# The order of one DMA queue in a four-layer attention kernel: batch 1's queries and keys, and the contexts of the batches

## The chip, the cores and the metric

The kernel runs on one core of a Trainium2 chip. The metric is the device time of one execution in microseconds (us), as the median of several runs.

## The reference

Eight sequences (B = 8) of 100 tokens and 512 channels attend to eight contexts of 361 rows. Four layers follow each other; the change lies in the first, a grouped-query cross-attention with 32 heads of 16 channels, 8 key/value heads, a mask, an output product, a residual and a layer norm:

```python
q = hidden_state @ Wq + bq
k = encoder_hidden_state @ Wk + bk
v = encoder_hidden_state @ Wv + bv
q = q.reshape(b, l, KVH, GROUPS, HD).transpose(0, 2, 3, 1, 4)
k = k.reshape(b, s, KVH, HD).transpose(0, 2, 1, 3)
v = v.reshape(b, s, KVH, HD).transpose(0, 2, 1, 3)
scores = jnp.einsum('bkgld,bksd->bkgls', q, k) * scale
scores = scores + encoder_attention_mask[:, :, None, :, :]
attn = jax.nn.softmax(scores, axis=-1)
out = jnp.einsum('bkgls,bksd->bkgld', attn, v)
out = out.transpose(0, 3, 1, 2, 4).reshape(b, l, H)
x = out @ Wo + bo + hidden_state
return layer_norm(x) * gamma + beta
```

The other three layers (a recurrent one, a plain attention, and one with two attentions and an MLP) take what this one leaves in `X`.

## The kernel before

`grouped_attention` (L195) is the attention of layer 0. Five engines run their own programs and meet at semaphores: PE multiplies, VectorE and ScalarE do the softmax, GpSimd prepares small operands, and SP (SyncE) issues every DMA transfer, one after the other, waiting in between where a transfer needs a semaphore. A transfer that SP has not reached is not issued, whatever else is ready.

The eight batches run in order. A batch has 25 tiles of 128 query rows (`TILES`); for each, PE makes scores in one of three banks (L656, the first tile of a batch at L651 to L653), VectorE masks them and takes the maximum (L550), ScalarE takes the exponential (L474), PE turns the tile (L594, five tiles behind), and the turned tiles are multiplied by the values (L606, L613). The batch's keys and values are made one batch ahead, between the score tiles: the keys of batch b+1 at tiles 1 to 4 of batch b (`make_keys`, L575), the values at tiles 13 to 18 (`make_values`, L584). Both read the context of batch b+1 from `ctx`, which has two buffers; `value_full` counts the batches whose values are made.

Scores need their operands stacked in a layout that only a transfer can make. So the queries of all batches are first made in three groups (batch 0; 1 to 3; 4 to 7), stored to DRAM (`store_queries`, L353) and read back per batch into `qs` by six loads (`stack_queries`, L308). Keys go the same way per batch: once VectorE has finished them (`k_done`, L493), two stores, a wait for their landing, and six loads into `ks` (`stack_keys`, L316). PE waits for `qs`, `ks` and GpSimd's `only` at a batch's first tile.

A batch leaves its unnormalised output and the sums of its softmax. SP stores the output in two halves and the sums beside it (`store_output`, L328), loads the sums in a packed form (`pack_sums`, L337), VectorE takes their reciprocal (`invert_sums`, L513, called at the 24th tile of the next batch), and SP stores that and, when it has landed, reads it back in eight wide loads (`widen_inverse`, L343); GpSimd scales the output with them (L422). Each mask is loaded one batch ahead (`load_mask`, L305).

For the end of the layer SP also loads `X` (the residual, 100 rows of 8 times 512 values) and the four tensors of `late` (output bias, output weight, gamma, beta). GpSimd adds the bias to `X` (L436) before it prepares `only` for batch 2 (L440).

SP's order in the middle of the layer is written out by hand: first the loads and stores up to batch 0 (L359 to L378), then `X`, the last store of queries and the late loads, then a loop over the batches. In round b of the loop, SP loads the mask of batch b+1, stacks its queries and keys, stores the output of batch b-1, packs its sums, loads the context of batch b+2, and widens the inverse of batch b-1. Round 0 only stacks batch 1 and loads context 2.

Of the kernel before, what the change touches and what calls it, by code (L numbers as in the profile page):

```python
# [12 lines left out]
B, L, C = 8, 100, 512  # L13
# [174 lines left out]
TILES = 1 + BLOCKS * KV0  # L188
# [6 lines left out]
def grouped_attention(nc, a, X, ident, columns, column, qh, ql, Wk, Wv, bv, heads_of, ctx, outT, late, last_out, queries, keys,  # L195
# [19 lines left out]
    with Scope(nc, "ga") as sc:  # L215
# [28 lines left out]
        query_out = [sc.sem(f"query_out{i}") for i in range(len(SPANS))]  # L244
# [56 lines left out]
        def _(sp):  # L301
            def load_context(b):
                sp.dma_start(ctx[:, b % 2], ctxT[b]).then_inc(ctx_in[b % 2], 16)

            def load_mask(b):  # L305
                sp.dma_start(maskb[:, b % 2], mask[b]).then_inc(mask_in[b % 2], 16)

            def stack_queries(b):  # L308
                for e in range(2):
                    for slot in range(SLOTS):  # L310
                        row = (e * SLOTS + slot) * D0
                        sp.dma_start(qs[row:row + D0, b % 2, :, e].bitcast(F32),
                                     queries[Q_PART[slot]].rearrange("(p e d) b n -> e d b p n", e=2, d=D0)[e, :, b]).then_inc(
                                         qs_in[b % 2], 16)

            def stack_keys(b):  # L316
                sp.wait_ge(k_done, b + 1)
                for part, k in enumerate((kh, kl)):
                    sp.dma_start(keys[b % 2, part], k[:, b % 2].bitcast(F32)).then_inc(keys_out[b % 2], 16)
                sp.wait_ge(keys_out[b % 2], 32 * (b // 2 + 1))  # L320
                for e in range(2):
                    for slot in range(SLOTS):
                        row = (e * SLOTS + slot) * D0
                        sp.dma_start(ks[row:row + D0, b % 2].bitcast(F32),
                                     keys[b % 2, K_PART[slot]].rearrange("(p e d) s -> e d p s", e=2, d=D0)[e]).then_inc(
                                         ks_in[b % 2], 16)

            def store_output(b, quad):  # L328
                sp.wait_ge(y_done, QUADS * b + quad + 1)
                for j in range(4):  # L330
                    row = (4 * quad + j) * D0
                    sp.dma_start(outT[row:row + D0, b].rearrange("d h l -> d (h l)"),
                                 y[32 * j:32 * j + D0, quad, :]).then_inc(y_out[quad], 16)
                if b + 1 < B:
                    sp.dma_start(row_sums[b, 4 * quad:4 * quad + 4, :], y[D0:P:32, quad, :]).then_inc(y_out[quad], 16)

            def pack_sums(b):  # L337
                for quad in range(QUADS):
                    sp.wait_ge(y_out[quad], 80 * (b + 1))
                sp.dma_start(packed[:, b % 2], row_sums[b].rearrange("g n -> (g n)").rearrange("(p k) -> p k", k=NS)).then_inc(  # L340
                    packed_in, 16)

            def widen_inverse(b):  # L343
                sp.wait_ge(inverse_done, b + 1)
                sp.dma_start(inverses[b].rearrange("g n -> (g n)").rearrange("(p k) -> p k", k=NS), inverse[:, b % 2]).then_inc(
                    inverse_out, 16)
                sp.wait_ge(inverse_out, 16 * (b + 1))
                if b >= 2:
                    sp.wait_ge(scaled, b - 1)
                for g in range(KV0):  # L350
                    sp.dma_start(wide[g * D0:(g + 1) * D0, b % 2], inverses[b, g:g + 1].broadcast_to([D0, HG * L])).then_inc(wide_in, 16)

            def store_queries(i):  # L353
                first, end = SPANS[i]
                sp.wait_ge(query_low, CC * (i + 1))
                for part, q in enumerate((qh, ql)):
                    sp.dma_start(queries[part, :, first:end, :], q[:, first:end].rearrange("p b c l -> p b (c l)").bitcast(F32)).then_inc(
                        query_out[i], 16)
# [17 lines left out]
            load_context(1)  # L376
            load_mask(1)
            store_queries(1)  # L378
            sp.dma_start(X, a["x"].rearrange("b l c -> l b c")).then_inc(X_in, 16)
            store_queries(2)  # L380
            for tile, source in late:
                sp.dma_start(tile, source).then_inc(late_in, 16)
            for i in (1, 2):
                sp.wait_ge(query_out[i], 32)
            sp.wait_ge(tails_kept, 4)
            for b in range(B):
                if b and b + 1 < B:
                    sp.wait_ge(masked_done, TILES * b)
                    load_mask(b + 1)
                if b + 1 < B:  # L390
                    if b:
                        sp.wait_ge(score_full, TILES * b)
                    stack_queries(b + 1)
                if b:
                    store_output(b - 1, 0)
                if b + 1 < B:
                    stack_keys(b + 1)
                if b:
                    store_output(b - 1, 1)
                    pack_sums(b - 1)  # L400
                if b + 2 < B:
                    sp.wait_ge(value_full, b + 2)
                    load_context(b + 2)
                if b:
                    widen_inverse(b - 1)
            store_output(B - 1, 0)
            store_output(B - 1, 1)
            sp.wait_ge(late_in, 16 * len(late))
# [2713 lines left out]
```

## Time and profile before

| | us |
|---|---|
| median of 3 runs | 2663.64 |
| lowest and highest | 2663.09, 2669.42 |
| the profiled execution | 2664.75 |
| its span, first to last instruction | 2663.0 |
| PE busy in the span | 2457.7 |
| layer 0's attention, until its last output is issued | about 270 |

The profiled execution is a single one; its own time stands 1.1 us above the median. The rows further down are from it, in us from the start of its span. Engines are named PE (matmul), DVE (VectorE), ACT (ScalarE), POOL (GpSimd) and SP; SP has no busy time of its own, so its timeline lists the transfers that it issues, and a pause between two of them is a wait. "[7.28 <-issue]" behind an instruction is the idle time of its engine ahead of it and what the profile holds for its end. A number behind "x" counts instructions that follow each other and are shown as one.

### The profile page before, as it was taken

The numbers are of one execution on the slowest core, as the hardware profiler recorded it, in microseconds if no ns is written. First come the engines' busy times: TensorE is split into PE (matmuls) and PEld (weight loads), VectorE is DVE, ScalarE is ACT, GpSimd is POOL, SyncE is SP. The second block draws the span as 40 slices with busy tenths as digits, with TensorE's granted clock in tenths as the row PEclk, the third lists the DMA queues.
The fourth block names the chain that finished last, engine by engine and source line by source line (L and its number), as shares of the span: only waits on it lengthen the run. The fifth ranks groups of instructions, "written<-read, shape, count | busy, mean of one in ns | idle before, by whom it ended". The sixth has DMA issues, their size and how long they took to land. (4 is left out here: it accounts for less than half of the span.)

```text
span 2663.0 us, 37768 instructions
## 1 busy us (share of the span) xinstructions
PE 2457.7 (92%) x13976; PEld 2162.7 (81%) x13976; DVE 1385.2 (52%) x2360; ACT 1151.1 (43%) x2473; POOL 753.3 (28%) x386
## 2 busy tenths in 40 slices
PE   7998689989999689899899999979999999999698
PEld 5675434479896457799899999979998999999698
DVE  4666631278885633233366665633334556664632
ACT  3786212233333432223476666622246666664320
POOL 1100322252220450442143342406204243431300
PEclk9999879999998799899999999999999999999799
DMA  7552253589994157434876665625287566663300
GB/s 234 131 135 67 84 211 113 135 249 237 240 234 154 67 179 241 143 137 158 298 238 211 202 208 177 196 86 184 107 298 254 189 205 215 218 198 110 115 16 25
DMA packets 237306, 459.14 MB, mean 172 GB/s; under 512 B 90588, under 2 KB 133620, under 8 KB 236356
## 3 DMA queue, kind: packets, MB, share of 16 engines
q1 hardware_dynamic: 237124, 456.73, 55.2%
q8 instruction: 112, 1.84, 0.3%
q14 instruction: 70, 0.57, 0.1%
HBM read 345.46 MB, written 119.37 MB: 175 GB/s over the span
## 5 line engine op out<-in xcount | busy, mean ns | idle before, releaser
L2007 PE MATMUL att_ring<-ca_pp,att_arena 128*128 128x400 f32 (+1 forms) x2304 | 431.3, 345 | 11.3 <-issue 9.0
L2007 PEld LDWEIGHTS att_ring<-ca_pp,att_arena 128*128 128x128 f32 (+1 forms) x2304 | 417.6, 189 | 18.1 <-issue 17.9
L2077 POOL TENSOR_TENSOR att_arena<-att_arena 128x1448 fp32r<-128x1448 f32 x64 | 212.3, 3317 | 611.7 <-ACT att_arena L2084 611.7
L2007 PE MATMUL att_ring<-att_arena,qk_wh 128*128 128x362 f32 x1024 | 256.4, 332 | 0.0
L2693 DVE TENSOR_TENSOR ca_yl<-att_ring,att_arena 128x400 fp32r<-128x400 f32 x256 | 146.6, 573 | 189.0 <-ACT att_arena L2651 189.0
L2007 PE MATMUL att_ring<-att_arena,qk_wl 128*128 128x362 f32 x512 | 173.2, 338 | 18.5 <-POOL att_arena L2264 18.2
L2007 PEld LDWEIGHTS att_ring<-att_arena,qk_wh 128*128 128x128 f32 x1024 | 185.5, 192 | 0.0
L2651 ACT ACTIVATE att_arena<-att_ring 128x400 fp32r<-128x400 f32 x256 | 128.8, 503 | 84.2 <-PE att_ring L2007 84.1
L2090 ACT ACTIVATE att_kstage<-att_score,att_shift 100x362 f32<-100x362 f32 x256 | 143.7, 562 | 43.4 <-DVE att_shift L2103 43.4
L1075 ACT ACTIVATE rec_stage<-rec_fbank,rec_columns 128x361 f32<-128x361 f32 x128 | 72.1, 563 | 197.3 <-PE rec_fbank L2007 196.6
L2007 PE MATMUL att_score<-att_arena 128*100 128x362 f32 x768 | 144.4, 338 | 0.0
L550 DVE CUSTOM_DVE_ANT_0 ga_masked<-ga_score,ga_maskb 128x361 f32<-128x361 f32 x200 | 103.4, 530 | 62.3 <-PE ga_score L656 52.3
L2007 PE MATMUL att_ring<-att_arena,ca_woh 128*128 128x400 f32 x512 | 135.0, 345 | 0.0
L2095 ACT ACTIVATE att_kstage<-att_kstage,att_share 100x362 f32<-100x362 f32 x256 | 132.2, 606 | 5.2 <-DVE att_share L2108 5.2
L2645 ACT ACTIVATE ca_pp<-att_ring 128x400 fp32r<-128x400 f32 (+1 forms) x192 | 83.0, 511 | 108.3 <-PE att_ring L2745 103.3
L2394 DVE TENSOR_SCALAR att_kstage<-att_ring,att_columns 128x361 f32<-128x361 f32 x64 | 37.9, 592 | 173.9 <-PE att_ring L2007 173.9
L2007 PEld LDWEIGHTS att_score<-att_arena 128*100 128x100 f32 x768 | 124.6, 169 | 1.1
L474 ACT ACTIVATE ga_probs<-ga_masked,ga_top 128x361 f32<-128x361 f32 x200 | 116.3, 595 | 15.5 <-DVE ga_top L550 15.3
L1161 DVE TENSOR_TENSOR_SCAN rec_work<-rec_wb,rec_work 128x1600 f32<-128x1600 f32 x32 | 117.8, 3682 | 2.6 <-DMA rec_wb<-kept_decay 2.6
L2101 DVE TENSOR_REDUCE att_top<-att_score 100x1 f32<-100x362 f32 x256 | 117.5, 521 | 1.2 <-PE att_score L2007 1.2
L2323 ACT ACTIVATE att_kstage<-att_ring,att_columns 128x361 f32<-128x361 f32 x64 | 36.1, 563 | 185.6 <-PE att_ring L2007 185.6
L2007 PEld LDWEIGHTS att_ring<-att_arena,qk_wl 128*128 128x128 f32 x512 | 98.3, 192 | 22.0 <-issue 11.8
(408 smaller groups left out, 5880.1 us busy)
## 6 DMA issues: line engine op xcount, KB each, us to landing
att_arena<-ctx_parts SPq DMA_DIRECT2D x64, 1024.0 KB, 5.9
att_arena<-keys SPq DMA_DIRECT2D x64, 724.0 KB, 5.2
att_arena<-ctx_parts SPq DMA_DIRECT2D x64, 420.0 KB, 7.0
queries<-att_arena SPq DMA_DIRECT2D x64, 400.0 KB, 6.7
att_arena<-queries SPq DMA_DIRECT2D x64, 400.0 KB, 4.0
keys<-rec_stage SPq DMA_DIRECT2D x32, 724.0 KB, 4.2
keys<-att_kstage SPq DMA_DIRECT2D x32, 724.0 KB, 3.2
l_arena<-kept_value SPq DMA_DIRECT2D x176, 100.0 KB, 5.7
```

Source lines behind the costliest of these rows:

```text
L474: nc.scalar.activation(probs[:, n % RP, 0:S], masked[:, n % RM, :], ACT.Exp, bias=top[:, n % RM:n % RM + 1], scale=-1.0).then_inc(exp_done, 1)
L550: nc.vector.tensor_tensor_reduce(masked[:, n % RM, :], score[n % RS][:, 0:S], maskb[:, b % 2, lb, :], -1.0, 3.0e38, ALU.add, ALU.min, top[ ...
L1075: nc.scalar.activation(stage[:, step % 2, h, 0:S], fbank[u % RING_F][:, 0:S], ACT.Identity, bias=column[:, i, group * G3 + h, 1:2]).then_i ...
L1161: nc.vector.tensor_tensor_scan(work[m % RING_W][:], wb[:, b % 2].rearrange("p j n -> p (j n)"), work[m % RING_W][:], 0.0, ALU.mult, ALU.ad ...
L2007: issued = nc.tensor.matmul(out, x, y, start=(first and k == 0), stop=(last and k == count - 1))
L2077: self.nc.gpsimd.tensor_tensor(self.kl[:, n % 2].bitcast(F32R), self.kl[:, n % 2], self.kh[:, n % 2].bitcast(F32), ALU.subtract).then_inc( ...
L2090: self.nc.scalar.activation(self.probs[:, n % 2, h, :], self.score[h][0:L, 0:SP], ACT.Exp, bias=self.shift[:, n % 2, h:h + 1], scale=float ...
L2095: self.nc.scalar.activation(self.probs[:, n % 2, h, :], self.probs[:, n % 2, h, :], ACT.Copy, scale=self.share[:, n % 2, h:h + 1]).then_in ...
L2101: self.nc.vector.reduce_max(self.top[:, n % 2, h:h + 1], self.score[h][0:L, 0:SP], AX_X).then_inc(self.top_done, 1)
L2645: nc.scalar.activation(pp[0:rows, i, 0, :], bank_of("turn", n, i)[0:rows, 0:G3 * L], ACT.Copy).then_inc(turn_high, 1)
L2651: nc.scalar.activation(yh[:, c, :, n % BH, :], bank_of("y", n, c)[:, 0:G3 * L].rearrange("p (h l) -> p h l", l=L), ACT.Copy).then_inc(y_hi ...
L2693: nc.vector.tensor_tensor(yl[:, c, :, n % BH, :], bank_of("y", n, c)[:, 0:G3 * L].rearrange("p (h l) -> p h l", l=L), yh[:, c, :, n % BH, ...
```

## The change

Only the order on SP's queue changes, with the waits that belong to it. The transfers are the same, and the other engines' programs are as before.

Ahead of the loop, the last group of queries is stored, and batch 1's queries and keys are stacked, before `X` is loaded. Behind `X` comes the load of context 2, which now waits for the values of batch 0 alone (`value_full` of 1), and then the late loads. Batch 1's stack of queries waits for the second group's store alone.

In the loop, which now starts at round 1, the context of batch b+2 is loaded at the head of round b, where it waits for the values of batch b, in place of behind the packed sums, where it waited for those of batch b+1.

```diff
             load_mask(1)
             store_queries(1)
+            store_queries(2)
+            sp.wait_ge(query_out[1], 32)
+            stack_queries(1)
+            stack_keys(1)
             sp.dma_start(X, a["x"].rearrange("b l c -> l b c")).then_inc(X_in, 16)
-            store_queries(2)
+            sp.wait_ge(value_full, 1)
+            load_context(2)
             for tile, source in late:
                 sp.dma_start(tile, source).then_inc(late_in, 16)
-            for i in (1, 2):
-                sp.wait_ge(query_out[i], 32)
+            sp.wait_ge(query_out[2], 32)
             sp.wait_ge(tails_kept, 4)
-            for b in range(B):
-                if b and b + 1 < B:
+            for b in range(1, B):
+                if b + 2 < B:
+                    sp.wait_ge(value_full, b + 1)
+                    load_context(b + 2)
+                if b + 1 < B:
                     sp.wait_ge(masked_done, TILES * b)
                     load_mask(b + 1)
-                if b + 1 < B:
-                    if b:
-                        sp.wait_ge(score_full, TILES * b)
+                    sp.wait_ge(score_full, TILES * b)
                     stack_queries(b + 1)
-                if b:
-                    store_output(b - 1, 0)
+                store_output(b - 1, 0)
                 if b + 1 < B:
                     stack_keys(b + 1)
-                if b:
-                    store_output(b - 1, 1)
-                    pack_sums(b - 1)
-                if b + 2 < B:
-                    sp.wait_ge(value_full, b + 2)
-                    load_context(b + 2)
-                if b:
-                    widen_inverse(b - 1)
+                store_output(b - 1, 1)
+                pack_sums(b - 1)
+                widen_inverse(b - 1)
```

Two places on SP's queue show it. The first is the stretch from the second store of queries to the loop. In the rows, `l_qh` and `l_outT` are the high and low parts of the queries, `ga_kh` and `ga_kl` those of the keys, `l_keys` and `l_queries` their places in DRAM, and square brackets name the semaphores waited for. Before:

```order
L357 DMA l_queries<-l_qh 128x1200 [waits ga_query_low]
L357 DMA l_queries<-l_outT 128x1200
L379 DMA state_X<-in_x 100x8x512
L357 DMA l_queries<-l_qh 128x1600 [waits ga_query_low]
L357 DMA l_queries<-l_outT 128x1600
L382 DMA l_bias<-in_L_bo 100x512
L382 DMA l_Wo<-in_L_Wo 128x4x512
L382 DMA l_gamma<-in_L_gamma 100x512
L382 DMA l_beta<-in_L_beta 100x512
L312 DMA ga_qs<-l_queries 16x4x400 [waits ga_tails_kept,ga_query_out2,ga_query_out1]
L312 DMA ga_qs<-l_queries 16x4x400 x5
L319 DMA l_keys<-ga_kh 128x362 [waits ga_k_done]
```

And now:

```order
L357 DMA l_queries<-l_qh 128x1600 [waits ga_query_low]
L357 DMA l_queries<-l_outT 128x1600
L312 DMA ga_qs<-l_queries 16x4x400 [waits ga_query_out1]
L312 DMA ga_qs<-l_queries 16x4x400 x5
L319 DMA l_keys<-ga_kh 128x362 [waits ga_k_done]
L319 DMA l_keys<-ga_kl 128x362
L324 DMA ga_ks<-l_keys 16x4x362 [waits ga_keys_out1]
L324 DMA ga_ks<-l_keys 16x4x362 x5
L383 DMA state_X<-in_x 100x8x512
L303 DMA l_ctx<-in_ctxT 128x1448 [waits ga_value_full]
L387 DMA l_bias<-in_L_bo 100x512
L387 DMA l_Wo<-in_L_Wo 128x4x512
```

The stacks of batch 1 moved ahead of `X` and the late loads, and context 2, which stood behind the stacks, now stands behind `X`.

The second place is the end of one round of the loop and the head of the next, here from round 1 to round 2. Before:

```order
L335 DMA l_row_sums<-ga_y 4x400
L340 DMA ga_packed<-l_row_sums 128x25 [waits l0_last_out1,l0_last_out0]
L303 DMA l_ctx<-in_ctxT 128x1448 [waits ga_value_full]
L345 DMA l_inverses<-ga_inverse 128x25 [waits ga_inverse_done]
L351 DMA ga_wide<-l_inverses 16x400 [waits ga_inverse_out]
L351 DMA ga_wide<-l_inverses 16x400 x7
L306 DMA ga_maskb<-in_mask 128x1444 [waits ga_masked_done]
L312 DMA ga_qs<-l_queries 16x4x400 [waits ga_score_full]
```

And now:

```order
L340 DMA ga_packed<-l_row_sums 128x25 [waits l0_last_out1,l0_last_out0]
L345 DMA l_inverses<-ga_inverse 128x25 [waits ga_inverse_done]
L351 DMA ga_wide<-l_inverses 16x400 [waits ga_inverse_out]
L351 DMA ga_wide<-l_inverses 16x400 x7
L303 DMA l_ctx<-in_ctxT 128x1448 [waits ga_value_full]
L306 DMA ga_maskb<-in_mask 128x1444 [waits ga_masked_done]
L312 DMA ga_qs<-l_queries 16x4x400 [waits ga_score_full]
```

The load of the context moved from between the packed sums and the inverse to a place ahead of the mask and the queries, past the store of the inverse and the eight wide loads. The row of `l_ctx` is context 3's before (the end of round 1) and context 4's now (the head of round 2); context 3 goes out at the head of round 1 now.

## Rows read from the trace of the kernel before

**Rows 1.** the timeline of PE at the heads of batches: start, duration, instruction, [idle before]
```profile
71.06 0.64 PE L651 MATMUL ga_score<-ga_kh,ga_only 128*128 128x362 f32 x1 [7.28 <-issue]
74.43 1.41 PE L575 MATMUL ga_front<-l_ctx,l_Wk 128*128 128x362 f32 x2
...
98.37 0.41 PE L651 MATMUL ga_score<-ga_kh,ga_only 128*128 128x362 f32 x1
...
123.14 0.41 PE L651 MATMUL ga_score<-ga_kh,ga_only 128*128 128x362 f32 x1
...
230.50 0.41 PE L651 MATMUL ga_score<-ga_kh,ga_only 128*128 128x362 f32 x1
```

**Rows 2.** PE's waits from 100 to 240 us: who for whom, total, times, longest
```profile
PE ga_front L575 <- DMA l_ctx<-in_ctxT: 7.2, 4, 2.5
```

**Rows 3.** stretches: busy time and count by engine, granted clock, DMA share, GB/s
```profile
40.00:43.00 3.00, 1.60 (x6) 0.70 (x5) 0.67 (x2) 0.59 (x1) 0.21 (x1) 1.00 0.67 141
71.00:72.00 1.00, 0.94 (x3) 0.97 (x4) 0.00 (x0) 0.00 (x0) 1.00 (x2) 0.50 0.97 394
76.00:77.00 1.00, 1.00 (x7) 0.89 (x5) 0.82 (x3) 0.18 (x1) 0.00 (x0) 0.68 1.08 138
```

**Rows 4.** the timeline of SP's DMA issues, batch 1's stacks, no idle shown
```profile
42.75 0.33 SPq L357 DMA_DIRECT2D l_queries<-l_qh  x1
...
45.54 2.55 SPq L382 DMA_DIRECT2D l_beta<-in_L_beta  x1
54.49 2.67 SPq L312 DMA_DIRECT2D ga_qs<-l_queries  x6
...
58.10 1.83 SPq L319 DMA_DIRECT2D l_keys<-ga_kl  x1
65.24 2.66 SPq L324 DMA_DIRECT2D ga_ks<-l_keys  x6
```

**Rows 5.** the timeline of VectorE where batch 1's keys are finished
```profile
48.67 0.59 DVE L493 SCALAR_TENSOR_TENSOR ga_kl<-ga_front,ga_bk,ga_kh 128x362 fp32r<-128x362 f32 x1 [0.75 <-ACT ga_kh L455]
```

**Rows 6.** the timeline of SP's DMA issues in its rounds for batches 1 to 6
```profile
98.61 0.32 SPq L345 DMA_DIRECT2D l_inverses<-ga_inverse  x1
100.08 3.57 SPq L351 DMA_DIRECT2D ga_wide<-l_inverses  x8
103.69 0.42 SPq L306 DMA_DIRECT2D ga_maskb<-in_mask  x1
...
130.42 0.42 SPq L306 DMA_DIRECT2D ga_maskb<-in_mask  x1
...
138.03 0.49 SPq L319 DMA_DIRECT2D l_keys<-ga_kl  x1
140.75 2.66 SPq L324 DMA_DIRECT2D ga_ks<-l_keys  x6
...
149.29 0.43 SPq L303 DMA_DIRECT2D l_ctx<-in_ctxT  x1
150.88 0.32 SPq L345 DMA_DIRECT2D l_inverses<-ga_inverse  x1
153.74 3.57 SPq L351 DMA_DIRECT2D ga_wide<-l_inverses  x8
...
190.86 0.46 SPq L319 DMA_DIRECT2D l_keys<-ga_kl  x1
195.56 2.66 SPq L324 DMA_DIRECT2D ga_ks<-l_keys  x6
...
211.35 0.42 SPq L306 DMA_DIRECT2D ga_maskb<-in_mask  x1
```

**Rows 7.** the timeline of VectorE: the reciprocal at a batch's 24th tile
```profile
123.68 0.31 DVE L517 RECIPROCAL ga_inverse<-ga_packed 128x25 f32<-128x25 f32 x1 [0.55 <-DMA ga_packed<-l_row_sums]
...
230.82 0.32 DVE L517 RECIPROCAL ga_inverse<-ga_packed 128x25 f32<-128x25 f32 x1 [0.33 <-DMA ga_packed<-l_row_sums]
```

**Rows 8.** the timeline of GpSimd where the bias is added to X
```profile
62.94 9.84 POOL L436 TENSOR_TENSOR state_X<-state_X,l_bias 100x512 f32<-100x512 f32 x8 [18.81 <-DMA l_beta<-in_L_beta]
```

## The prediction

> **What bounds the kernel now.** All of the change lies on SP's queue in layer 0's attention, the first 270 of 2663 us, so I looked only at that stage: at PE's timeline for its holes, at what ends them, and then along SP's queue, which issues every transfer there. I call the k-th round of SP's loop "round k"; it runs while PE works on batch k.
>
> PE has two kinds of holes. Once, at the head of batch 1, it sits idle for 7.28 us up to 71.06 [rows 1]. The last load of batch 1's keys is what comes last: the keys were stored by 58.10, but SP got their landing only at 65.24, and then issued the six loads [rows 4]. The clock is at 0.50 when PE resumes and recovers within the stretch 76 to 77, whose mean is 0.68 [rows 3], some 5.3 us after the restart. The second kind: four times PE waits for the context of the batch after next, 7.2 us together [rows 2].
>
> Those four waits are not PE's own pace. Batch 2, the one from 2 to 6 without such a wait, takes 24.77 us (98.37 to 123.14), while SP's heads of rounds 2 to 6 go from 103.69 to 211.35, 26.9 us a round [rows 1, 6]. In these rounds SP waits for nothing of PE: it issues, waits for the landing of the stored keys (138.03 to 140.75), issues on, waits for the packed sums' reciprocal (149.29 to 150.88), then for the stored inverse (150.88 to 153.74), and spends 3.6 us on eight loads [rows 6]. VectorE in turn waits for the packed sums before its reciprocal, in batch 2 by 0.55 us and in batch 6 by 0.33 [rows 7]. So **SP's round is a closed loop that is longer than PE's batch**, and PE meets it at two places: the context's landing and the packed sums. The change takes the first away and leaves the second.
>
> **Term A, the start.** Batch 1's keys are ready at 49.26 (48.67 and 0.59) [rows 5]. SP now has nothing else to issue then: the queries went out from 42.75 on, and their stacks behind them. The second store of keys goes out at about 49.7. Its landing costs between 2.7 us (138.03 to 140.75 [rows 6]) and 7.1 (58.10 to 65.24 [rows 4]); the long one had X and the late loads ahead of it, and now only queries are, so I take 4.3: 54. Six loads of keys take 2.7 to issue, and the last has landed 5.8 after the first issue (65.24 to 71.06), at about 59.8, at worst 62.6. Batch 0 ends at 63.78 (71.06 less 7.28). The wait of 7.28 us goes.
>
> What is late next is context 2. PE needs it one tile into batch 1, and it now stands behind X, which stands behind the keys. X starts at about 58. In the stretch 40 to 43, where X is what moves, the rate is 141 GB/s at a DMA share of 0.67 [rows 3]; X is 1.64 MB, so 11.6 us at most, and I take 11. Context 2 (0.74 MB) at the 394 GB/s of the stretch 71 to 72 [rows 3] takes 1.9, and 0.8 to be told: 71.7. Before, its first matmul ran at 74.43 [rows 1]: 2.7 earlier. So the hole of batch 1 moves one tile on, to about 65.1 (63.78 and 1.3 for the first tile), and is some 6.6 us long; it is not gone. The clock falls in it again, and recovers 5.3 us after the restart, at 77.0; before, only 2 us behind the 74.43 were slow. 3.3 us more at half the clock cost up to 1.65; I take 1.5. A is -2.7 and 1.5, **-1.2**.
>
> That holds if SP follows. The four late loads took from 54.49, when the queries had landed, to 62.94, when GpSimd had the last of them [rows 4, 8], 8.5 us; I take 9 behind context 2 (71): 80. Context 3 and mask 2 at 1.9 each: 83.8; queries and keys of batch 2 landed 2.3 after the late loads before (62.94 to 65.24): 86.1. From there to the store of the inverse SP took 10.1 us (140.75 to 150.88 [rows 6]): 96.2, which is ahead of 98.61 less 1.2. So round 1 is PE's by one us, and head 2 comes at 102.5. GpSimd's eight additions to X (9.84 us [rows 8]) end at about 91, and its masks for batch 2 are needed at 97: 6 us of cover. Bounds of A: -2.7 if the clock stays up; +3.1 if the keys land at 56.8, X takes 11.6, and the queries of batch 2 (0.61 MB) move at the 138 GB/s of 76 to 77 [rows 3], 4.4 us in place of 2.3 (keys at 91.6, inverse at 101.7).
>
> The page "DMA: Bandwidth & Descriptors" of the Trainium skill, section "Why a DMA increments its semaphore by 16 and not by 1", says that a transfer over 100 partitions is split over 10 of the 16 DMA engines, the lowest, and one over 128 over all. X has 100 rows, and the share of 0.67 in rows 3 is near 10 of 16; by that rule the context's portion on the ten must wait out X, the sum stays, and the first rival below would have no chance. No row names an engine, so I leave it one.
>
> **Term B, the rounds.** Rounds 2 to 5 load the context at their head. Three things change in each. Its issue cost nothing before, since it lay in the wait for the packed sums (149.29 to 150.88); at the head it costs 0.47. Its transfer now runs ahead of mask and queries, so the keys' landing can come later by 0 to 1.9 us. In round 3 they landed 2.7 after the issue, in round 5 4.7 (190.86 to 195.56 [rows 6]), so the queue is about empty then in one round and not in the other: I take 0.6. And it no longer runs ahead of the inverse: that wait was 2.86 in round 3, behind the context, and 1.47 in round 1 (98.61 to 100.08 [rows 6]), where the context had gone before: -1.4, or 0 if the difference has another cause. 0.47 and 0.6 less 1.4 is -0.3 a round, **-1.2** for four; bounds 4 times (0.47 - 1.4) is -3.7, and 4 times (0.47 + 1.9) is +9.5. The four waits of rows 2 go, and come back as VectorE's wait before the reciprocal [rows 7], about 2 us a batch.
>
> **Term C, batch 7.** Before, PE had just begun batch 7 (230.50) when the reciprocal ran (230.82) [rows 1, 7]. With that wait alone, PE can use its three score banks and be a tile further on: a tile is 24.77 over 25, **-1.0** (0 to -1.2). Behind batch 7 nothing changes, and the other layers move with it.
>
> **Sum.** -1.2 -1.2 -1.0 = -3.4. The profiled run took 2664.75 (span 2663.0): 2661.3; it is 1.1 above the median of 2663.64, so I predict 2660.2, 0.13% less. This case's own range, with no two bounds at their ends together: 2656 to 2668.
>
> **Rivals.** *The DMA queue pays in full.* In rounds 2 to 5 the context delays the keys by its whole 1.9 us, and the inverse's wait stays at 2.86, since it was not the context's. Place: SP's wait between the stores and the loads of keys. From a delay of 0.9 a round, with the inverse's gain, or of none without it, the rounds get longer. B is +9.5: +7.3, 2671, and 2675 with A at +3.1. Round 5 of before speaks for it, round 1's inverse against it.
>
> *X does not hold context 2.* A third of the DMA share is free beside X. Batch 1 then starts at 63.78 without a hole and takes 24.77, batch 2 starts at 88.6 in place of 98.37, and A is -9.8: 2651.6. Against it: keys stored at 58.10 waited until 65.24, past the late loads.
>
> *PE is not tied to SP's round.* Then the contexts' waits are simply gone: five batches of 24.77 from 97.2 put batch 7 at 221.0 in place of 230.50, -9.5, 2654.1. The page "DMA: Bandwidth & Descriptors", section "Rules for kernel authors", gives this case: issue a DMA early, wait for it late, and its cost overlaps. Against it stand the two waits of VectorE in rows 7, which are there already, while the contexts still hold PE back.
>
> **How the numbers follow.** Forecast 0.71, the queue in full 0.14, X beside context 2 0.08, PE free of SP 0.07. A measurement here can tell about 0.3%, 8 us, from no change. Below 2655.6 lie the two fast rivals and the forecast's edge: 0.17. Above 2671.6 lie half of the slow rival and the other edge: 0.10. The range from 2653 to 2671 leaves out X's rival, the upper half of the slow one, and little else.
>
> **What would show it.** PE's idle before L651 of batch 1 gone, and a wait of 5 to 7 us before the first L575 of that batch (A; none at all is the second rival). No wait for contexts later, and VectorE's wait before the reciprocal grown to about 2 us in batches 2 to 6 (that SP leads; if it stays under 0.6, PE is free). SP's heads 2 to 6 some 26.6 us apart (B; at 28 or more the queue pays). The store of the inverse followed by the loads 1.5 us later. I am wrong at the root if batch 7 starts before 222, or after 238.

## The result, and the profile after

The changed kernel takes 2670.95 us (median of 15 runs, 2665.75 to 2679.20) against 2664.52 (15 runs) before: 1.0023 times as long, interval 1.0017 to 1.0030. That is just inside the stated range of 2653 to 2671, but on the other side: a gain of 3.4 us was forecast, to 2660.2, and 6.4 us are lost. The profiled run took 2670.59, its span is 2668.8.

The loss is made in layer 0 and carried through: the first multiplication of the next stage starts at 279.0 in place of 273.3, and the rest of the span is 2389.8 and 2389.7 long. The two profiles do not begin batch 0 at the same time (the first row is from before, the second from after):

```profile
42.83 0.41 PE L651 MATMUL ga_score<-ga_kh,ga_only 128*128 128x362 f32 x1 [1.40 <-issue]
```

```profile
41.91 0.40 PE L650 MATMUL ga_score<-ga_kh,ga_only 128*128 128x362 f32 x1 [1.40 <-issue]
```

This start lies between 41.6 and 43.7 in the runs below, under the old front and under the new one, so the 0.9 us are scatter. Counted from there, the next stage starts 6.7 later. This section counts from the start of the span, as the prediction does; each loss at a place is 0.9 larger when it is counted from batch 0. Three places answer to the terms of the prediction.

**The start.** The timeline of PE, heads of batches 1, 2 and 7, and the first use of context 2:

```profile
62.64 0.41 PE L650 MATMUL ga_score<-ga_kh,ga_only 128*128 128x362 f32 x1
...
74.40 0.97 PE L574 MATMUL ga_front<-l_ctx,l_Wk 128*128 128x362 f32 x1 [9.68 <-DMA l_ctx<-in_ctxT]
...
99.23 0.41 PE L650 MATMUL ga_score<-ga_kh,ga_only 128*128 128x362 f32 x1
...
235.72 0.41 PE L650 MATMUL ga_score<-ga_kh,ga_only 128*128 128x362 f32 x1
```

Batch 1 starts 8.4 us earlier than in [rows 1], without a wait, and then the hole opens one tile on, as the prediction said; but it is 9.68 us long, not 6.6. The stretches in it (busy time by engine, granted clock, DMA share, GB/s):

```profile
65.00:68.00 3.00, 0.00 (x0) 0.00 (x0) 0.00 (x0) 0.97 (x3) 0.00 (x0) 1.00 1.06 211
68.00:71.00 3.00, 0.00 (x0) 0.00 (x0) 0.00 (x0) 0.00 (x0) 0.00 (x0) 0.51 0.89 250
71.00:74.00 3.00, 0.00 (x0) 0.00 (x0) 0.00 (x0) 0.00 (x0) 0.00 (x0) 0.50 1.02 324
74.00:77.00 3.00, 2.60 (x7) 1.99 (x8) 0.69 (x3) 0.05 (x1) 0.00 (x0) 0.50 1.09 190
77.00:80.00 3.00, 3.00 (x13) 2.02 (x13) 1.79 (x5) 1.64 (x4) 0.00 (x0) 0.79 0.86 182
```

The DMA share stands at 0.89 to 1.06 all through the hole, so the queue was at work, though at that share it moved anything from 211 to 324 GB/s. The clock falls to 0.50, the lower of its two levels, and is back within the last stretch. Batch 1 takes 36.59 us (62.64 to 99.23): one batch of 24.77, the hole, and 2.1 that are left. The slow clock can account for most of these. A mean of 0.79 in the last stretch puts its return at about 78.3, 3.9 us behind the restart, and half the clock for so long costs up to 1.9 (an estimate from these rows).

SP's issues, from batch 1's keys to head 2:

```profile
53.85 2.66 SPq L324 DMA_DIRECT2D ga_ks<-l_keys  x6
56.55 0.41 SPq L383 DMA_DIRECT2D state_X<-in_x  x1
...
58.94 4.33 SPq L387 DMA_DIRECT2D l_gamma<-in_L_gamma  x1
...
63.76 5.05 SPq L303 DMA_DIRECT2D l_ctx<-in_ctxT  x1
...
83.47 0.43 SPq L319 DMA_DIRECT2D l_keys<-ga_kl  x1
91.94 3.99 SPq L324 DMA_DIRECT2D ga_ks<-l_keys  x6
...
103.00 0.33 SPq L345 DMA_DIRECT2D l_inverses<-ga_inverse  x1
104.56 3.57 SPq L351 DMA_DIRECT2D ga_wide<-l_inverses  x8
108.17 0.42 SPq L303 DMA_DIRECT2D l_ctx<-in_ctxT  x1
```

The landing of stored keys is read from the loads that SP issues once it has it. Batch 1's keys land at 53.85 (54 was predicted), but batch 2's at 91.94 (86.1 predicted, 91.6 at worst), 8.5 us after their store. Before, the same keys took 2.7:

```profile
82.61 0.43 SPq L319 DMA_DIRECT2D l_keys<-ga_kl  x1
85.34 2.66 SPq L324 DMA_DIRECT2D ga_ks<-l_keys  x6
```

VectorE now waits for batch 0's packed sums (its timeline at the reciprocal), and head 2 is 4.5 us later than in [rows 6]:

```profile
102.66 0.32 DVE L516 RECIPROCAL ga_inverse<-ga_packed 128x25 f32<-128x25 f32 x1 [3.43 <-DMA ga_packed<-l_row_sums]
```

**The rounds.** Heads 2 to 6 come at 108.17, 135.02, 162.74, 190.97 and 217.71, 27.4 apart in place of 26.9. PE waits for no later context (four waits in [rows 2]). Instead VectorE waits longer for the packed sums. Total, times and longest were, between 100 and 240 (the 0.55 and 0.33 of [rows 7] are two of the five):

```profile
DVE ga_inverse L517 <- DMA ga_packed<-l_row_sums: 4.1, 5, 1.7
```

and are now, between 100 and 245:

```profile
DVE ga_inverse L516 <- DMA ga_packed<-l_row_sums: 18.6, 6, 4.5
```

SP's own waits in the four rounds 2 to 5 (total, times, longest), before (103.6 to 211.4):

```profile
SPq L324 <- DMA l_keys<-ga_kl: 11.3, 4, 4.2
SPq L351 <- DMA l_inverses<-ga_inverse: 9.5, 4, 2.5
SPq L339 <- DMA l_row_sums<-ga_y: 5.4, 4, 2.0
SPq L345 <- DVE ga_inverse L517: 5.2, 4, 1.7
```

and after (108.1 to 217.8):

```profile
SPq L324 <- DMA l_keys<-ga_kl: 14.4, 4, 4.2
SPq L345 <- DVE ga_inverse L516: 7.3, 4, 2.4
SPq L339 <- DMA l_row_sums<-ga_y: 4.5, 4, 1.1
SPq L351 <- DMA l_inverses<-ga_inverse: 4.2, 4, 1.1
```

The inverse's wait loses 5.3, close to the 5.6 forecast; the keys' wait gains 3.1 and the reciprocal's 2.1. All of SP's waits there, with the small ones that are not shown, sum to 33.1 before and 31.7 after, so SP waits less and its rounds are longer. The rest is in the issuing itself: the issue times of these rounds sum to 70.1 before and 73.0 after. This is a balance. The queries' stacks behind context and mask took 10.3 and 13.7 for 24 of them, and the loads of the keys about 2.5 more; the stores of the outputs, among which the slow issues were before, took about 4 less. Minimum, median and maximum in ns, and first and last start, before and after:

```profile
L312 SPq DMA_DIRECT2D ga_qs<-l_queries x24: 420/426/476, 104.2 to 186.9; - x24
L332 SPq DMA_DIRECT2D l_outT<-ga_y x32: 523/589/1882, 107.0 to 200.1; - x32
```

```profile
L312 SPq DMA_DIRECT2D ga_qs<-l_queries x24: 424/444/1342, 109.1 to 194.5; - x24
L332 SPq DMA_DIRECT2D l_outT<-ga_y x32: 523/589/596, 112.8 to 207.6; - x32
```

**The end.** Head 6 is 6.36 us late (217.71 against 211.35) and batch 7 5.22 (235.72 against 230.50): a gain of 1.1, where 1.0 was forecast.

So the 5.2 us at batch 7 are +4.5 at the start, +1.9 in the rounds and -1.1 at the end. The start's 4.5 in turn are 0.9 on PE (batch 2 starts at 99.23 in place of 98.37; 1.8 counted from batch 0) and 3.6 on SP: from the start of batch 2 to head 2 it took 5.3 before (98.37 to 103.69) and 8.9 now.

### The profile page after: what moved, and what is told of

Its sections match the earlier page's. It is cut to its first block and busy times, and to the rows that moved or that the text cites. A ratio compares the mean times of both kernels' runs of the same rounds, so it can differ in the third digit from the quotient of the medians.

```text
span 2668.8 us, 37768 instructions
## 1 busy us (share of the span) xinstructions
PE 2457.7 (92%) x13976; PEld 2159.7 (81%) x13976; DVE 1389.0 (52%) x2360; ACT 1149.9 (43%) x2473; POOL 751.5 (28%) x386
## 5 line engine op out<-in xcount | busy, mean ns | idle before, releaser
L2076 POOL TENSOR_TENSOR att_arena<-att_arena 128x1448 fp32r<-128x1448 f32 x64 | 212.5, 3320 | 605.7 <-ACT att_arena L2083 605.7
L2089 ACT ACTIVATE att_kstage<-att_score,att_shift 100x362 f32<-100x362 f32 x256 | 143.9, 563 | 43.7 <-DVE att_shift L2102 43.6
```

The costliest lines, as they stand in the source:

```text
L2076: self.nc.gpsimd.tensor_tensor(self.kl[:, n % 2].bitcast(F32R), self.kl[:, n % 2], self.kh[:, n % 2].bitcast(F32), ALU.subtract).then_inc( ...
L2089: self.nc.scalar.activation(self.probs[:, n % 2, h, :], self.score[h][0:L, 0:SP], ACT.Exp, bias=self.shift[:, n % 2, h:h + 1], scale=float ...
```

## The experiments

Places in layer 0 are read from one profiled run of each; "S0" is the start of batch 0, which differs by up to 2 us between executions, so starts are compared from there where that matters. "Layer 0" followed by a time is the start of the next stage's first multiplication counted from S0: 230.5 before, 237.1 in the changed kernel. Ratios are to the kernel before, run on the same chip beside each; its own median moved between 2664.5 and 2667.2, so kernels are compared by ratio and not by median. The rest of the span, behind layer 0, varies by some us (2384 to 2395), so a total says less than a place. Line numbers shift with the edits.

### The changed kernel once more

> The changed kernel once more, for how far the places in layer 0 move from one execution to the next: if the loss at the front is the order's and not of one execution, the context's hole is again 9 to 10.5 us, batch 2's keys land 91 to 93, and head 2 comes at 107 to 109.

It took 2666.48, in a single run. Context 2 came at 75.58 behind a hole of 10.07, the keys at 92.78 and head 2 at 109.72. Against S0 (42.7) that is 32.9, 50.1 and 67.0, and in the first profile (S0 41.9) 32.5, 50.0 and 66.3. Head 2 is past its mark by about what S0 is later. Layer 0 is 237.4, as long as in the first profile; the total is smaller because the rest of the span took 2384.6. The loss at the front belongs to the order.

### Each half alone

The new front with the loop's contexts where they were:

```diff
 (against the changed kernel)
-                if b + 2 < B:
-                    sp.wait_ge(value_full, b + 1)
-                    load_context(b + 2)
...
                 pack_sums(b - 1)
+                if b + 2 < B:
+                    sp.wait_ge(value_full, b + 2)
+                    load_context(b + 2)
                 widen_inverse(b - 1)
```

> The new front alone: batch 1's stacks ahead of X, context 2 and the late loads; in the loop the contexts go out behind the packed sums, as in the kernel before. Theory Q (the loss is made at the front, by X and the late loads standing ahead of batch 2's keys on SP's queue, so that SP's round 1 ends late): head of round 2 at 106 to 107 (108.2 in the changed kernel, 103.7 before), rounds of 26.9 us again, the four waits of PE for contexts back, 2667 to 2669. Rival R (the loss is made in the rounds, by the contexts at their heads): 2664 to 2665, as before. Rival H (the loss is PE's hole of 9.7 us for context 2): 2670 to 2671, as the changed kernel.

The ratio is 1.0010 (0.9997 to 1.0022). Context 2 comes at 75.6 behind a hole of 10.09 and head 2 at 105.9 (context 3 goes out behind the packed sums here, not ahead of batch 2's keys). A round takes 27.2, and PE waits four times for a context again (5.9 us). Layer 0 is 235.9. The old front with the new loop:

```diff
 (against the kernel before, in the loop)
+                if b + 2 < B:
+                    sp.wait_ge(value_full, b + 1)
+                    load_context(b + 2)
...
-                if b + 2 < B:
-                    sp.wait_ge(value_full, b + 2)
-                    load_context(b + 2)
```

> The new loop alone: contexts at the heads of rounds 1 to 5; the front is that of the kernel before. Theory Q: front as before (batch 2 at 98.4, head of round 2 at 103.7), rounds of 27.4 us, batch 7 one us earlier against SP's head: 2665 to 2666.5. Rival R: the whole loss is here, 2670 to 2671. Rival H: no hole for context 2 other than before, 2663 to 2665.

The ratio is 1.0001 (0.9992 to 1.0009). Head 2 comes at 102.2, a round takes 27.3, and VectorE's waits for the packed sums are 2.6 to 4.4. Layer 0 is 232.1. Neither half alone gains. By the totals the new loop alone is not the whole loss, and the new front alone could be. Layer 0 tells them apart: the front alone costs 5.5 us and the loop alone 1.6, and both together 6.7. The place of the contexts in the loop, behind the sums or at the head, moves a round by 0.2 to 0.4 us.

### The hole for context 2

Context 2 issued ahead of X:

```diff
-            sp.dma_start(X, a["x"].rearrange("b l c -> l b c")).then_inc(X_in, 16)
             sp.wait_ge(value_full, 1)
             load_context(2)
+            sp.dma_start(X, a["x"].rearrange("b l c -> l b c")).then_inc(X_in, 16)
```

> The changed kernel with the load of context 2 ahead of X in place of behind it; nothing else. Both expect context 2 at about 61 and PE's hole in batch 1 gone. Theory Q: the bytes ahead of batch 2's keys stay the same, they land at 88 to 92, VectorE waits for the packed sums that much longer in batch 1, head of round 2 at 105 to 108: 2667 to 2671. Rival H: the 9.7 us and the slow clock behind them are won, 2659 to 2662.

The ratio is 1.0012 (1.0002 to 1.0021). The hole for the context is gone, and PE and VectorE stop a batch later (their timelines, and SP's issues):

```profile
97.12 0.64 PE L650 MATMUL ga_score<-ga_kh,ga_only 128*128 128x362 f32 x1 [7.68 <-DMA ga_ks<-l_keys]
```

```profile
100.27 0.32 DVE L516 RECIPROCAL ga_inverse<-ga_packed 128x25 f32<-128x25 f32 x1 [11.09 <-DMA ga_packed<-l_row_sums]
```

```profile
79.20 0.44 SPq L319 DMA_DIRECT2D l_keys<-ga_kl  x1
91.16 2.66 SPq L324 DMA_DIRECT2D ga_ks<-l_keys  x6
```

Batch 2's keys are stored 4.3 us earlier than in the changed kernel and land only 0.8 earlier, 12 us after the store. Head 2 comes at 105.69, and the total is in theory Q's range, not in rival H's: the hole is not the whole cause, and batch 2's keys wait for the queue's traffic. But it is a large part. S0 is late here (43.7), and counted from it batch 2 starts 3.9 us earlier than in the changed kernel and layer 0 is 232.8, so 4.3 of the 6.7 us are won back.

### X ahead of everything

X issued behind batch 0's stacks, where SP and the queue wait for PE anyway, and context 2 right behind batch 1's keys:

```diff
             stack_keys(0)
+            sp.dma_start(X, a["x"].rearrange("b l c -> l b c")).then_inc(X_in, 16)
             store_queries(0)
...
             stack_keys(1)
-            sp.dma_start(X, a["x"].rearrange("b l c -> l b c")).then_inc(X_in, 16)
             sp.wait_ge(value_full, 1)
```

> The changed kernel with X loaded behind batch 0's stacked keys, at about 21 us, where the queue has little to do, and so context 2 directly behind batch 1's keys, ahead of the late loads. Theory Q: batch 2's keys land at 76 to 80, head of round 2 at 92 to 96, rounds of 27.4 us, batch 7 at 224 to 227: 2654 to 2659. Rival H: no more than the context first of X gives, 2659 to 2662. Risk for both: X delays batch 0's queries; PE needs them at 42.8 us.

The median is 2660.40, the ratio 0.9970 (0.9959 to 0.9981). There is no hole, batch 2 starts at 88.1, and head 2 comes at 97.39. But the late loads still stand ahead of batch 2's keys:

```profile
72.37 0.43 SPq L319 DMA_DIRECT2D l_keys<-ga_kl  x1
81.72 3.57 SPq L324 DMA_DIRECT2D ga_ks<-l_keys  x6
...
97.39 0.42 SPq L303 DMA_DIRECT2D l_ctx<-in_ctxT  x1
```

and the rounds are 27.6 long, so that of the 10.3 us gained at the start of batch 2 only about 3 are left when the layer ends (next stage at 269.9; layer 0 is 227.6, 2.9 less than before). Here SP's round sets the pace from batch 2 on: VectorE's wait for the packed sums is 15.7 us between 100 and 240, and PE waits for no context. Theory Q's marks for the keys, head 2, batch 7 and the time are missed by 0.6 to 1.7 us, and the total lies in rival H's range. But H put this no lower than context 2 ahead of X, which is not so: the ratios are 0.9970 and 1.0012.

### The late loads out of the front

The changed kernel with output weight, gamma and beta at the head of round 7:

```diff
-            for tile, source in late:
-                sp.dma_start(tile, source).then_inc(late_in, 16)
+            sp.dma_start(late[0][0], late[0][1]).then_inc(offset_in, 16)
...
             for b in range(1, B):
+                if b + 1 == B:
+                    for tile, source in late[1:]:
+                        sp.dma_start(tile, source).then_inc(late_in, 16)
```

> The changed kernel with the output weight, gamma and beta taken out of the front and loaded at the head of round 7; X, context 2 and the bias stay where they are. Theory Q (batch 2's queries and keys pay for all that the front put ahead of them): context 3, mask 2, queries and keys of batch 2 land some 5 us earlier, near 86 in place of 91.9, VectorE's wait of 3.43 for the first packed sums goes, head 2 comes near 103 in place of 108.2, and the whole is 2664 to 2667. The hole of batch 1 stays: context 2 is at PE between 73 and 74.5. Rival (the late loads ride in room that the queue has): the keys within 1 us of 91.9, 2669 to 2672.

The ratio is 1.0007 (0.9994 to 1.0020). PE's hole, and SP's issues up to head 2:

```profile
75.34 0.97 PE L576 MATMUL ga_front<-l_ctx,l_Wk 128*128 128x362 f32 x1 [10.36 <-DMA l_ctx<-in_ctxT]
```

```profile
84.06 0.43 SPq L319 DMA_DIRECT2D l_keys<-ga_kl  x1
86.83 2.66 SPq L324 DMA_DIRECT2D ga_ks<-l_keys  x6
...
105.13 0.42 SPq L303 DMA_DIRECT2D l_ctx<-in_ctxT  x1
```

The keys' landing takes 2.8 us from the store in place of 8.5, VectorE waits for no packed sums in batch 2, and head 2 follows the start of batch 2 (99.83) by 5.3, as before the change. So the 3.6 us on SP are the late loads' (one profile of each). The hole and the 0.9 on PE stay: context 2 is there no sooner without the late loads, in whose place context 3, mask 2 and the queries are in flight. Head 2 gains 3 and not 5, because the batch itself now comes last. The total missed its mark: the median of 2669.30 lies in the rival's range. Layer 0 is 235.4, so of the 3 us at head 2 only 1.7 reach its end.

### X in 96 and 4 rows

```diff
-            sp.dma_start(X, a["x"].rearrange("b l c -> l b c")).then_inc(X_in, 16)
+            rows = a["x"].rearrange("b l c -> l b c")
+            sp.dma_start(X[0:96], rows[0:96]).then_inc(X_in, 16)
+            sp.dma_start(X[96:L], rows[96:L]).then_inc(X_in, 16)
```

> The changed kernel with the load of X split into rows 0 to 95 and rows 96 to 99. If X's 100 rows use only a part of the DMA engines and 96 rows use more of them, X takes 6 to 8 us in place of 11 and more, context 2 is there near 70 in place of 74.4, batch 2's keys land near 87 in place of 92, and the whole is 3 to 5 us under the changed kernel (2666 to 2668). If the bytes of X count, whatever their rows: context 2 and the keys within 0.5 us of the changed kernel, 2670 to 2672.

The median is 2667.92, the ratio 1.0006 (0.9996 to 1.0016), just below the changed kernel's interval (1.0017 to 1.0030). Layer 0 is 234.5, 2.6 less.

```profile
72.79 0.97 PE L576 MATMUL ga_front<-l_ctx,l_Wk 128*128 128x362 f32 x1 [7.44 <-DMA l_ctx<-in_ctxT]
```

From S0 (42.6) the context is 2.3 us earlier than in the changed kernel, and so are the keys, which land at 90.37; 4 and 5 were expected. So the shape of X's transfer counts, but most of the hole remains without it. No run splits X in another way, so the number of rows and the split itself are not told apart. The page "DMA: Bandwidth & Descriptors" of the Trainium skill, section "Why a DMA increments its semaphore by 16 and not by 1", gives a transfer over 100 partitions 10 of 16 engines and one over 96 all of them. The 2.3 us agree with it in sign; no row here names an engine.

### The contexts behind the inverse

The changed kernel, the front as it is; in the loop, the context of batch b+3 is issued between the store of the inverse and the wait for its landing (context 3 ahead of the loop; `widen_inverse` is called for the batch before the round's, hence b + 4 below):

```diff
             def widen_inverse(b):
...
                     inverse_out, 16)
+                if b + 4 < B:
+                    sp.wait_ge(value_full, b + 3)
+                    load_context(b + 4)
                 sp.wait_ge(inverse_out, 16 * (b + 1))
```

> The changed kernel with the contexts of the rounds moved once more: in round b the context of batch b+3 is issued between the store of the inverse and the wait for its landing, not at the head. The front is untouched, so head 2 should come at 107 to 109. Theory D (at the head the context delays the keys by all that it moves, some 1.8 us in the changed kernel against 1.07 forecast): the keys land 10 to 11 us after the head in place of 12.0 to 12.8, the rounds take 25 to 25.8 in place of 27.4, batch 7 starts at 229 to 231 in place of 235.7, and the whole is 2664 to 2667. Rival S (the context's place does not matter, VectorE's wait for the packed sums sets the pace): rounds of 27 and more, 2669 to 2672.

Head 2 comes at 108.32, as without this edit, and head 6 at 210.00: 25.4 us a round, 2 less than in the changed kernel. SP's waits in rounds 2 to 5 (108.3 to 210.1):

```profile
SPq L324 <- DMA l_keys<-ga_kl: 9.2, 4, 2.4
SPq L354 <- DMA l_inverses<-ga_inverse: 2.8, 4, 1.0
```

The keys' wait is 5.2 shorter than with the context at the head, the issue times are back (69.9 in all), and the inverse is not delayed by a context that is issued behind its store. Batch 7 starts at 228.0, the next stage at 271.3. Theory D holds for the keys and the rounds, and batch 7 is a us ahead of its mark. Layer 0 is 229.6, 7.5 less than in the changed kernel. The total does not follow as far and missed its mark: the median is 2668.51, the ratio 1.0007 (0.9995 to 1.0019), some 4 us under the changed kernel. The places are from the fastest of the twelve runs (2659.22); layer 0 of the others was not recorded, so where the rest of the gain stays is open.

### The keys' stores ahead of the outputs

The kernel before, with the keys' landing overlapped:

```diff
+                if b + 1 < B:
+                    store_keys(b + 1)
                 if b:
                     store_output(b - 1, 0)
                 if b + 1 < B:
-                    stack_keys(b + 1)
+                    load_keys(b + 1)
```

> The kernel before with one thing changed in each round: the two stores of batch b+1's keys are issued ahead of the first half of batch b-1's output, and the six loads of the keys behind it, so that the keys' landing passes while SP issues other transfers. Theory L (SP's serial round sets the pace of the rounds): some 2.5 us of the keys' wait leave each round, the heads of rounds 2 to 6 come about 25 apart in place of 26.9, batch 7 starts at 222 to 225 in place of 230.5, and the whole is 2657 to 2660. Rival P (PE and VectorE set the pace, SP follows them): the heads stay 26.9 apart, the wait only moves elsewhere, 2664 to 2667.

The ratio is 0.9992 (0.9982 to 1.0002). Heads 2 to 6 go from 103.1 to 208.5, 26.35 a round, neither 25 nor 26.9. Batch 7 starts at 227.0 and the median is 2663.73, both behind theory L's marks; layer 0 is 227.4, 3.1 less than before. In round 3:

```profile
132.77 0.44 SPq L319 DMA_DIRECT2D l_keys<-ga_kl  x1
...
138.80 2.67 SPq L326 DMA_DIRECT2D ga_ks<-l_keys  x6
```

The second store goes out 3.7 us after the head (129.03), where it was 7.6 (130.42 to 138.03 [rows 6]), but it lands 6.0 us after its issue, and so 9.8 after the head, where it was 10.3 (130.42 to 140.75). The other rounds are alike (9.4 to 9.9 after the head). So the keys' landing hardly follows the issue of their store. That points at what was issued ahead of them, mask and queries, though no run moved these. Theory L was right about SP and wrong about what its longest wait consists of.

### All of it together

X early, keys' stores ahead of the outputs, contexts behind the inverse:

> The order with X loaded behind batch 0's stacks and context 2 right behind batch 1's keys, with the same overlap of the keys' stores as above, and with the context of batch b+2 (counted from the round's batch, b+3) issued between the store of the inverse and its wait. Theory L: the front starts batch 2 near 88 and head 2 near 97, and the rounds, freed of both waits, take 25 in place of 27.6, so that batch 7 starts at 212 to 216; 2647 to 2651. Rival P: rounds of 27 or more as before, batch 7 at 226 to 228, 2659 to 2661. If the contexts delay the inverse by what they move (1.9 us a round), rounds are 26 to 27 and the time is 2654 to 2658.

The median is 2651.23, the ratio 0.9935 (0.9920 to 0.9950). Batch 2 starts at 89.1 and batch 7 at 213.8: 24.9 a batch, PE's own pace within 0.2. Layer 0 is 212.9. Then the late loads at round 7 as well:

> The same as the one with X early, the overlap and the contexts behind the inverse, but only the bias is loaded early; the output weight, gamma and beta are loaded at the head of round 7. Theory Q (the late loads ahead of batch 2's operands cost the front their time on the queue): batch 2's keys land some 5 us earlier than with them, head 2 comes near 93 in place of 97, and the whole is 2645 to 2649 if the rounds go on at PE's pace. Rival (the queue has room there, PE's pace sets batch 2's start): head 2 within 1 us of the kernel with late loads in front, and the same time within 1 us. Against a gain stands round 7, where the outputs of batch 6 follow 8 us of loads: then layer 1 starts later than the start of batch 7 tells.

The median is 2650.39, the ratio 0.9929 (0.9914 to 0.9944), no different from the one above: batch 2's keys land at 77.7, but head 2 comes at 96.2, where it was 97.0. The rival was right about the time. The head tells less, since batch 0 took 2.6 us longer in this profile: behind the start of batch 2 it comes by 5.3 in place of 7.9, so SP is freed of 2.6 us, which PE's pace then hides. And with X in 96 and 4 rows:

> The fastest order so far (X early, the late loads at round 7, the keys' stores ahead of the outputs, contexts behind the inverse) with X as 96 and 4 rows. There X runs ahead of batch 1's queries and delays its keys, which land at 58.1 against 53.8 in the changed kernel, and batch 1 starts 2.5 us late. If X takes 2 to 3 us less in two pieces, as it did in the changed kernel, batch 1 starts near 64 in place of 66.1 and the whole is 2647 to 2649. If those transfers are bound by something else, 2650 to 2651.

The median is 2643.59, the ratio 0.9916 (0.9900 to 0.9931), the fastest and below both marks. Batches 1, 2 and 7 (PE's timeline), and VectorE's wait for the packed sums from 60 to 215:

```profile
63.35 0.41 PE L664 MATMUL ga_score<-ga_kh,ga_only 128*128 128x362 f32 x1
...
88.13 0.41 PE L664 MATMUL ga_score<-ga_kh,ga_only 128*128 128x362 f32 x1
...
212.02 0.41 PE L664 MATMUL ga_score<-ga_kh,ga_only 128*128 128x362 f32 x1
```

```profile
DVE ga_inverse L530 <- DMA ga_packed<-l_row_sums: 1.7, 4, 0.7
```

Batch 1 takes 24.78 us, batches 2 to 6 as much on average, and SP hides behind PE. Whether the rows of X gave the last step is not shown: its interval overlaps the one before, and in that one's profile batch 0 took 23.3 us in place of 21.1 at a granted clock of 0.73 in the stretch 46 to 50. Layer 0 is 212.5, only 0.4 less than with X in one piece and the late loads in front, so in these two profiles most of the difference lies behind layer 0.

## Why the prediction was wrong

**What bounds it** was read rightly. SP's round is a loop longer than PE's batch, and PE meets it at two places; with the contexts out of the way VectorE's wait for the packed sums took over, 18.6 us in six batches, more than the 2 a batch forecast. (That SP waits for nothing of PE there is true but for 1.3 us in four rounds.) The rival that PE is free of SP fell, and with it, here, the rule of the page "DMA: Bandwidth & Descriptors" of the Trainium skill, section "Rules for kernel authors", as this rival took it. The page's own words are only that the fixed setup cost overlaps. Contexts issued 12 to 14 us earlier in rounds 2 to 5 gained nothing: PE no longer waits for them, and the rounds became 0.5 us longer.

**Term A** failed: +4.5 in place of -1.2, outside its own bound of +3.1 (+5.4 counted from batch 0). Up to batch 1's keys it is right within 0.2 us (0.8 from batch 0, so part of that is luck). Two steps behind it are mis-sized. Context 2 was put at 71.7 and came at 74.40, though X went out 1.5 earlier than assumed (0.5 from batch 0): X and the context took 17.8 us from X's issue, not 13.7. The sum gave the context 394 GB/s, the rate of a stretch without X, for its 1.9 us behind X, and let X start at 58 while batch 1's key loads were still landing; the stretches of the hole move 211 to 324 GB/s for everything in flight, and splitting X into 96 and 4 rows won back 2.3. Taking the late loads away won nothing there, so the rest of the step stays open. Batch 2 starts 2.0 later than forecast for that (3.0 from batch 0). The second is the late loads: "batch 2's keys at 86.1, round 1 is PE's by one us". GpSimd had the last of the late loads at 83.6, where 80 was forecast, and the keys came 8.3 behind them, where 6.1 was forecast. They landed at 91.94, just past the bound that was kept for a slow queue, and round 1 became SP's by 3.6. Taking the late loads away gave exactly these 3.6 back. The cover of one us was the weak step: the whole sum hung on it, and its own bound of 5.5 us on the keys' landing already exceeded it.

**Term B** failed: +1.9 in place of -1.2. The inverse's wait (-5.3; -5.6 forecast) and the uncovered issue (+2.1 at the reciprocal's wait; +1.9 forecast) are right. The keys' delay was taken as 0.6 a round beyond the issue; they landed 12.5 after the head on average, 10.7 before, so 1.3 beyond it. What the sum did not have is that SP's issues themselves change with what is ahead of them: slower for queries and keys behind a context and a mask, faster for the outputs, +2.9 in four rounds on balance. With the context moved behind the inverse both went, and so did 2 us a round. Rows 6 showed round 5 paying 2.0 more than round 3 for its keys already without a context ahead; the estimate sat too near the emptier round.

**Term C** is right (-1.1; -1.0).

**The rivals.** "The DMA queue pays in full" named the right mechanism and place: the keys behind the context. Its price of 9.5 for the rounds was too high, since the inverse did win its part: four times 0.47 and 1.9 less 1.4 is 3.9, and with A at its bound of 3.1 that would have given 2669.6. "X does not hold context 2" fell at the 9.68 us. (It is the second rival; the paragraph on the 100 rows calls it the first.) The marks for being wrong at the root were not crossed: batch 7 at 235.72 is short of 238, and the store of the inverse is followed by its loads 1.5 us later, as forecast. But heads 27.4 apart lie nearer to its mark of 28 than to 26.6.

## What to carry to other kernels

When one queue feeds everything, a transfer moved earlier can delay what is issued behind it until the queue runs empty: count the bytes in flight ahead of the next operand that someone waits for, and not only the wait that the move removes. Big loads that nobody needs soon belong where the queue idles for a computation, and a prefetch into the shadow of a wait that is there anyway (here behind the store of the inverse) and not at the head of a serial round. And where a sum rests on a cover of one us, the bound of what it must cover decides the sign.

## What the runs showed of the hardware

Transfers that SP issued did not land in the order of issue. In the kernel without the late loads, context 3 was issued at 58.26, mask 2 at 63.42 and the first two stacks of queries behind it. The rows give KB each and the median us from issue to landing, for what was issued from 58.2 to 58.4 and the two stacks of what was issued from 63.7 to 64.7 (the mask took 17.2):

```profile
l_ctx<-in_ctxT SPq DMA_DIRECT2D x1, 724.0 KB, 19.6
```

```profile
ga_qs<-l_queries SPq DMA_DIRECT2D x2, 100.0 KB, 9.2
```

The queries were there at 72.5 and 74.0, the context at 77.9 and the mask at 80.7.

The issue of a transfer, some 0.4 us in most rows here, took 4.33 and 5.05 us with X, context 2 and the late loads in flight (58.94 and 63.76 above), and 4.86 and 4.97 when the changed kernel ran once more. Without the late loads no issue there took more than 1.11, and with X loaded early (X ahead of everything) the late loads took 0.37 to 0.44 each. With X in 96 and 4 rows, for as many bytes, none took more than 2.56. So what was in flight held up SP too, and not by its bytes alone, and with SP all that it would do next.
